# Convolution stage: the twelve shift transfers of an image shared between ScalarE's and SyncE's queue

## The chip, the cores and the metric

The kernel runs on one core of a Trainium2 chip. The metric is the device time of one execution in microseconds (us), median of several runs, lower is better. The engines are named as the profile names them: PE (TensorE, with PEld for its weight loads), DVE (VectorE), ACT (ScalarE), POOL (GpSimd) and SP (SyncE, which here only issues DMA transfers). SPq is the row of SP's issues in a timeline: the time that SP spends on issuing, not the transfer.

## What is computed

The reference is a block of three layers over eight images of 384 channels and 32x32 pixels: a convolution with local correlations, attention, and a feed-forward network, each with a residual. Only the first layer is touched.

```
norm = jnp.sqrt(jnp.sum(feature * feature, axis=1, keepdims=True))
feat_n = feature / jnp.maximum(norm, EPS)
feat_pad = jnp.pad(feat_n, ((0, 0), (0, 0), (PAD, PAD), (PAD, PAD)))
corr = jnp.stack([jnp.sum(feat_pad[:, :, r:h + r, cc:w + cc] * feat_n, axis=1) for r, cc in _offsets()], axis=1)
x = jnp.concatenate([feature, corr], axis=1)
out = jnp.einsum('bchw,oc->bohw', x, conv_w) + conv_b[None, :, None, None]
```

Here `feature` is the group-normed input, and `_offsets()` is a list of 28 shifts (four lines of seven through the centre). So each image gets 28 extra channels: the correlation of each pixel with 28 neighbours. A correlation with the neighbour at (-r, -c) is that with the neighbour at (r, c), moved by that shift. The kernel uses this: it computes 12 forward correlations and the one with itself, and gets the 12 backward ones by moving rows.

## The kernel before

The program runs three stages one after the other, `conv_stage`, `attention_stage` and `ffn_stage`, with a barrier of all engines between them. In `conv_stage` the eight images go through a software pipeline that is written out in full: every engine runs `step(s, p)` for s = -2 to 8, and each engine executes its own instructions strictly in the order of the code. Semaphores alone tie the engines together. In step s an image s+2 gets its statistics, image s+1 its unit features, image s its correlations, and image s-1 its convolution.

What matters for the change, by engine and in the order of one step s:

- PE: `correlate(0)` (L263, tile `a_gram`) for image s; `squared_norms` of image s+1 (L285, tile `a_stat`), which waits for POOL; `correlate(1)`; `average` of image s+2 (L253); `convolve(s - 1)`; the second `average`; and `select(s)` (L274), which puts the forward correlations into the PSUM tile `a_corr`. `convolve` runs six times one matmul with the correlations (L297, tile `a_conv` from `a_cs`) and nine with the features (L302). Its two PSUM banks are freed by DVE's evictions: the third of the six waits for the first eviction, and so on.
- ACT: square roots of the norms of image s+1 (L473, `a_nrm`, two halves), which wait for PE's L285; the high part of the unit features (L478); the scale (L483); the high part of the features (L488); the squares of image s+2 (L495); then, after `select(s)`, four copies of the correlations into rows 0 to 15 of the float16 tile `a_cs` (L501), and one copy of these rows to rows 64 to 79 (L505).
- DVE: `keep_shifts` of the first half (L363), `statistics` (L405, L408), `invert_norms` (L372 to L379, which wait for ACT's L473), `keep_shifts` of the second half, `within_groups`; then six evictions (L397) in turn with the six pieces of `unit_features` (L385, L391); `features` (L429); and last the low parts of the correlations (L459).
- SP: in step s a load of an image (L210), then the shifts of image s-1, then its three stores to `after_conv` (L240).

The shifts are twelve transfers from `a_cs` to itself, one for each forward shift. Each moves three rows (high part, low part, high part again) from rows n, n+32 and n+64 to rows 16+n, 48+n, 80+n, later by d = 32·dr + dc pixels. Rows 16 to 27 of each group are the backward correlations. SP begins when L505 and L459 are done, which is at the end of step s-1 of the other engines, so the transfers of image s-1 are issued while these engines run the first half of step s. PE waits for all twelve in `convolve`:

```
pe.wait_ge(shifted[p], 16 * NF * (i // 2 + 1))
```

Images s and s-1 use two different `a_cs` tiles and two different semaphores `shifted[0]`, `shifted[1]`; each transfer adds 16 to its image's semaphore.

In steps 1 to 5 all the work named above is there. In step 6 there is no image s+2, so the statistics and both averages fall away. In step 7 there is no image s+1 either: `correlate(0)` and `correlate(1)` follow each other and `convolve(6)` comes next. In step 8 there is nothing but `convolve(7)`, right behind `select(7)`.

Of the kernel before, what the change touches and what calls it, by code (L numbers as in the profile page):

```python
# [22 lines left out]
NPIX = 1024  # L23
P = 128
KC = C // P
ROW = 32
# [7 lines left out]
def wait(eng, sem, value):  # L34

    if isinstance(value, int) and value <= 0:
        return
    eng.wait_ge(sem, value)
# [35 lines left out]
def image_tile(dram, image, lo=0, n=NPIX):  # L74

    return dram[bass.ds(image, 1), :, lo:lo + n].rearrange("a (k p) n -> p (a k) n", p=P)
# [11 lines left out]
def forward_column(kind, dr):  # L88

    return kind + 1 if dr == 0 else (kind - 1) * dr  # L90


FORWARD = [(dr, forward_column(kind, dr)) for dr in range(PAD + 1) for kind in range(KINDS)]
NF = len(FORWARD)
# [4 lines left out]
BACK = NF + SELF  # L99
CB = 32  # L100


def conv_stage(nc, x_in, w_main, w_corr, group_mean, masks, selectors, corr_start, out, n_images):
# [19 lines left out]
    CHUNKS = P // CB  # L123
    CHUNK = NPIX // CHUNKS
    CHIGH = CHUNKS + 1
    ctx = ExitStack()
    with ctx:
        N = Names(nc, ctx, "a")
# [26 lines left out]
        cs = [N.sb(f"cs{p}", [3 * CB, NPIX], F16) for p in range(2)]  # L155
# [10 lines left out]
        shifted = [N.sem(f"shifted{p}") for p in range(2)]  # L166
# [21 lines left out]
        chi_ready = N.sem("chi_ready")  # L188
        clo_ready = N.sem("clo_ready")
# [4 lines left out]
        def real(i):  # L194
            return 0 <= i < n_images

        def half(h):
            return slice(h * BANK, (h + 1) * BANK)

        def steps(step):  # L200
            for s in range(-2, n_images + 1):
                step(s, s % 2)

        def dmas(i, n=1):
            return 16 * n * (i // NX + 1)

        @block.sync
        def _(sp):
            def load(i):
                sp.dma_start(x[i % NX][:, :, :], image_tile(x_in, i)).then_inc(x_loaded[i % NX], 16)  # L210

            load(0)
            for dst, src in ((gmean[:, :, :], group_mean), (mask[:, :, :], masks),
                             (sel[:, :, :], selectors), (cs[0][:, :], corr_start),
                             (cs[1][:, :], corr_start)):
                sp.dma_start(dst, src).then_inc(c_loaded, 16)
            load(1)
            sp.dma_start(stage_w[:, :].rearrange("p (k n) -> p k n", k=KC),
                         w_main.rearrange("(k p) n -> p k n", p=P)).then_inc(w_loaded, 16)
            sp.dma_start(stage_c[:, :], w_corr).then_inc(w_loaded, 16)  # L220
            load(2)

            def step(s, p):
                q = 1 - p
                if real(s) and real(s + 3):
                    if s + 3 >= NX:
                        sp.wait_ge(stored[(s + 3) % NX], dmas(s + 3 - NX, KC))
                    load(s + 3)
                if real(s - 1):

                    sp.wait_ge(chi_ready, CHIGH * s)
                    sp.wait_ge(clo_ready, CHUNKS * s)
                    for n, (dr, dc) in enumerate(FORWARD):
                        d = dr * ROW + dc
                        sp.dma_start(cs[q][BACK + n:BACK + n + 2 * CB + 1:CB, d:NPIX],
                                     cs[q][n:n + 2 * CB + 1:CB, 0:NPIX - d]).then_inc(shifted[q], 16)
                for j in range(KC if real(s - 1) else 0):

                    sp.wait_ge(evicted, EV * (s - 1) + HALVES * (j + 1))
                    sp.dma_start(image_tile(out, s - 1)[:, j:j + 1, :], x[(s - 1) % NX][:, j:j + 1, :]  # L240
                                 ).then_inc(stored[(s - 1) % NX], 16)

            steps(step)
            for i in range(n_images - NX, n_images):
                sp.wait_ge(stored[i % NX], dmas(i, KC))

        @block.tensor
        def _(pe):
# [58 lines left out]
            def step(s, p):  # L307
# [18 lines left out]
                if real(s):  # L326
                    wait(pe, chi_ready, CHIGH * s)
                    wait(pe, clo_ready, CHUNKS * s)
# [7 lines left out]
        def _(dve):  # L336
# [96 lines left out]
            def step(s, p):  # L433
# [21 lines left out]
                if real(s):  # L455
                    for c in range(CHUNKS):
                        at = slice(c * CHUNK, (c + 1) * CHUNK)
                        dve.wait_ge(chi_ready, CHIGH * s + c + 1)
                        nc.vector.tensor_tensor(cs[p][CB:CB + BACK, at], corr[c * CB:c * CB + BACK, 0:CHUNK],  # L459
# [5 lines left out]
        @block.scalar  # L465
        def _(act):
            def step(s, p):
                q = 1 - p
                if real(s + 1):
                    wait(act, fn_ready, KC * (s + 1))  # L470
                    for h in range(HALVES):
                        act.wait_ge(ssq_ready, 2 * (s + 1) + 1 + h)
                        nc.scalar.activation(nrm[:, half(h)], stat[:, half(h)], ACT.Sqrt  # L473
                                             ).then_inc(norm_ready, 1)
                    wait(act, gram_ready, 2 * (s + 1))
                    for k in range(KC):
                        act.wait_ge(fn_ready, KC * (s + 1) + k + 1)
                        nc.scalar.activation(fn[0][:, k, 0:NPIX], sq[:, k, :], ACT.Copy  # L478
                                             ).then_inc(fnhi_ready, 1)
                if real(s + 2):  # L480
                    act.wait_ge(gvar_ready, s + 3)
                    wait(act, f_ready, KC * (s + 2))
                    nc.scalar.activation(rs[:, :], stat[:, BANK:BANK + KC], ACT.Sqrt, bias=eps[:, 0:1]  # L483
                                         ).then_inc(gstd_ready, 1)
                if real(s + 1):
                    wait(act, conv_ready, EV * s)
                    for k in range(KC):
                        nc.scalar.activation(fs[q][0][:, k, :], f[q][:, k, :], ACT.Copy  # L488
                                             ).then_inc(fhi_ready, 1)
                if real(s + 2):  # L490
                    for k in range(KC):
                        act.wait_ge(f_ready, KC * (s + 2) + k + 1)
                        if real(s + 1):
                            act.wait_ge(fnlo_ready, KC * (s + 1) + k + 1)
                        nc.scalar.activation(sq[:, k, :], f[p][:, k, :], ACT.Square  # L495
                                             ).then_inc(squared, 1)
                if real(s):
                    act.wait_ge(corr_ready, s + 1)
                    wait(act, conv_ready, EV * (s - 1))
                    for c in range(CHUNKS):  # L500
                        nc.scalar.activation(cs[p][0:BACK, c * CHUNK:(c + 1) * CHUNK],  # L501
                                             corr[c * CB:c * CB + BACK, 0:CHUNK], ACT.Copy
                                             ).then_inc(chi_ready, 1)
                    act.wait_ge(chi_ready, CHIGH * s + CHUNKS)
                    nc.scalar.activation(cs[p][2 * CB:2 * CB + BACK, :], cs[p][0:BACK, :], ACT.Copy  # L505
                                         ).then_inc(chi_ready, 1)

            act.wait_ge(set_up, 4)
            act.wait_ge(c_loaded, CONSTANTS)
            steps(step)  # L510

        @block.gpsimd
# [1254 lines left out]
def program(nc, x, conv_main, conv_corr, group_mean, masks, selectors, corr_start,  # L1767
            w_q, w_k, w_v, w_o, b_o, identity, w_in, b_in, w_out, out):

    n_images = x.shape[0]  # L1770
    after_conv = nc.dram_tensor("after_conv", [n_images, C, NPIX], F32, kind="Internal").ap()
    after_attention = nc.dram_tensor("after_attention", [n_images, C, NPIX], F32,
                                     kind="Internal").ap()
    conv_stage(nc, x, conv_main, conv_corr, group_mean, masks, selectors, corr_start,
               after_conv, n_images)
    attention_stage(nc, after_conv, w_q, w_k, w_v, w_o, b_o, identity, after_attention, n_images)
    ffn_stage(nc, after_attention, w_in, b_in, w_out, out, n_images)
# [39 lines left out]
```

## Time and profile before

| what | us |
|---|---|
| median of three runs | 2773.77 |
| the three runs | 2774.14, 2773.77, 2768.93 |
| the profiled execution | 2769.23 |
| its span, first to last instruction | 2767.4 |

The profiled execution is one more execution, with 1.8 us around its span. All times of the trace count from the start of that span. A row of a timeline is a group of like instructions: start, time from the first's start to the last's end, engine, line, operation, what it writes and reads, how many, and in brackets how long the engine stood idle before it and what ended that.

### The profile page before, as it was taken

What the parts mean: (1) busy time and instruction counts of PE and PEld (TensorE: products, weight loads), DVE (VectorE), ACT (ScalarE), POOL (GpSimd) and SP (SyncE); (2) the same over time, 40 slices, a digit from 0 to 9 for tenths busy, and PEclk for the clock granted to TensorE, in tenths of its full rate; (3) what the DMA queues carried; (4) which work ended last, traced back from release to release, by engine and by line L of the source; (5) the groups of instructions that cost most, each with busy time, mean ns of one, the idle gap of its engine ahead of it and who ended that gap; (6) DMA issues with size and microseconds to landing.
All of it is one profiled execution on the core that took longest, in us unless ns stands there. A gap on an engine that the chain in (4) does not pass through costs nothing. (4 is left out here: it accounts for less than half of the span.)

```text
span 2767.4 us, 82708 instructions
## 1 busy us (share of the span) xinstructions
PE 2527.4 (91%) x35488; PEld 1314.1 (47%) x35488; DVE 1861.5 (67%) x2383; ACT 1542.6 (56%) x2626; POOL 1423.7 (51%) x1113
## 2 busy tenths in 40 slices
PE   4888567999999999999999999988499999999999
PEld 3555334554555555555555555544144444444444
DVE  6887258888898898898998888885333333333332
ACT  2433035667666676676676677777344444444443
POOL 2333165778878877887887786778210101111010
PEclk8888878999999999999999999999799999999999
DMA  3121232113113113113121121110301101010100
GB/s 140 64 95 49 88 96 69 56 33 107 36 39 104 35 46 101 33 34 101 33 92 48 37 82 43 41 48 3 114 24 29 40 23 45 23 45 23 34 34 23
DMA packets 67534, 152.95 MB, mean 55 GB/s; under 512 B 13313, under 2 KB 17342, under 8 KB 67198
## 3 DMA queue, kind: packets, MB, share of 16 engines
q1 hardware_dynamic: 67198, 148.05, 16.8%
q8 instruction: 262, 4.29, 0.6%
q14 instruction: 74, 0.61, 0.1%
HBM read 59.17 MB, written 37.75 MB: 35 GB/s over the span
## 5 line engine op out<-in xcount | busy, mean ns | idle before, releaser
L1382 POOL TENSOR_TENSOR b_pair<-b_ex 128x512 f32<-128x512 f32 x768 | 980.0, 1302 | 309.8 <-ACT b_ex L1254 309.1
L1254 ACT ACTIVATE b_ex<-b_st 128x512 f32<-128x512 f32 x1536 | 869.8, 598 | 380.8 <-PE b_st L915 346.4
L1089 DVE TENSOR_REDUCE b_mxp<-b_mx 128x4 f32<-128x2048 f32 x384 | 877.0, 2284 | 131.7 <-PE b_mx L931 128.8
L915 PE MATMUL b_st<-b_qst,b_kst 97*32 97x256 f16 (+2 forms) x10944 | 557.4, 277 | 24.5 <-DMA b_qst<-b_shift 9.0
L1638 DVE TENSOR_TENSOR c_gs<-c_g,c_gs 128x512 f16<-128x512 f32 x192 | 133.7, 696 | 481.4 <-ACT c_gs L1711 481.4
L1559 PE MATMUL c_hid<-c_z,c_wi 128*128 128x512 f16 x1728 | 406.3, 381 | 11.3 <-DVE c_z L1631 11.3
L915 PEld LDWEIGHTS b_st<-b_qst,b_kst 97*32 97x32 f16 (+2 forms) x10944 | 246.5, 95 | 332.7 <-ACT b_ex L1254 178.5
L948 PE MATMUL b_pv<-b_ex,b_v 128*32 128x256 f32 x6144 | 402.6, 381 | 1.6 <-ACT b_pvs L1262 1.2
L1574 PE MATMUL c_acc<-c_gs,c_wo 128*128 128x512 f16 x1728 | 404.0, 379 | 0.0
L1707 ACT ACTIVATE c_g<-c_hid,c_bias 128x512 f32<-128x512 f32 x192 | 131.4, 684 | 363.5 <-PE c_hid L1559 363.3
L1559 PEld LDWEIGHTS c_hid<-c_z,c_wi 128*128 128x128 f16 x1728 | 169.6, 98 | 228.3 <-issue 20.1
L1744 POOL TENSOR_TENSOR c_xs<-c_x 128x512 f32<-128x512 f32 x16 | 21.0, 1312 | 477.2 <-DMA c_x<-after_attention 474.9
L1574 PEld LDWEIGHTS c_acc<-c_gs,c_wo 128*128 128x128 f16 x1728 | 169.1, 98 | 203.9
L959 PE MATMUL b_pv<-b_pair,b_ones 128*32 128x256 f32 x3072 | 233.5, 379 | 1.5 <-POOL b_pair L1382 1.5
L948 PEld LDWEIGHTS b_pv<-b_ex,b_v 128*32 128x32 f32 x6144 | 177.4, 110 | 99.3 <-issue 16.7
L931 PE MATMUL b_mx<-b_kst,b_qst 32*128 32x512 f16 x1536 | 152.8, 388 | 42.6 <-DVE b_mxp L1089 38.7
L872 PE MATMUL b_pj<-b_z,b_wq 128*32 128x512 f16 x1620 | 116.5, 384 | 15.3 <-DVE b_z L1072 11.3
L931 PEld LDWEIGHTS b_mx<-b_kst,b_qst 32*128 32x128 f16 x1536 | 38.7, 91 | 188.7 <-issue 108.8
L898 PE MATMUL b_pj<-b_ao,b_wo 128*32 128x512 f16 x1728 | 121.3, 379 | 4.6 <-ACT b_ot L1274 4.6
L1711 ACT ACTIVATE c_gs<-c_g 128x512 f16<-128x512 f32 x192 | 120.9, 630 | 6.0
L959 PEld LDWEIGHTS b_pv<-b_pair,b_ones 128*32 128x32 f32 x3072 | 92.7, 110 | 58.2 <-POOL b_pair L1382 2.0
L872 PE MATMUL b_pj<-b_z,b_wk 128*32 128x512 f16 x1620 | 117.5, 380 | 2.8 <-DVE b_staged0q L1082 2.8
(169 smaller groups left out, 2738.7 us busy)
## 6 DMA issues: line engine op xcount, KB each, us to landing
a_x<-in_x SPq DMA_DIRECT2D x8, 1536.0 KB, 9.2
after_conv<-a_x SPq DMA_DIRECT2D x24, 512.0 KB, 2.6
b_xl<-after_conv SPq DMA_DIRECT2D x8, 1536.0 KB, 9.7
b_qst<-b_staged0q SPq DMA_DIRECT2D x192, 64.0 KB, 2.4
b_kst<-b_staged0k SPq DMA_DIRECT2D x192, 64.0 KB, 2.0
b_v<-b_vstaged SPq DMA_DIRECT2D x24, 512.0 KB, 3.5
b_xr<-after_conv SPq DMA_DIRECT2D x8, 1536.0 KB, 7.7
after_attention<-b_xr SPq DMA_DIRECT2D x8, 1536.0 KB, 5.9
```

Of the source, the lines that this page charges most:

```text
L872: last = nc.tensor.matmul(bank[c:c + HEAD, :], ws[kind][a][:, k, g * P + c:g * P + c + HEAD], z[b][:, k, part * BANK:(part + 1) * BANK], s ...
L915: last = nc.tensor.matmul(st[n % NST][c:c + tile, j * QUERIES:(j + 1) * QUERIES], kst[g][0:depth, s, kt * P + c:kt * P + c + tile], qst[g] ...
L931: last = nc.tensor.matmul(mx[:, s, :], qst[g][rows, s, q0 + t * P:q0 + (t + 1) * P], kst[g][rows, s, half * BANK:(half + 1) * BANK], start ...
L948: last = nc.tensor.matmul(pv[s * HEAD:(s + 1) * HEAD, 0:QUERIES], v[g][:, kt, s * HEAD:(s + 1) * HEAD], ex[u % 2][e][s][:, j * QUERIES:(j ...
L959: last = nc.tensor.matmul(pv[s * HEAD:(s + 1) * HEAD, QUERIES:BANK], ones[:, :], pair[u % 2][s][:, e * QUERIES:(e + 1) * QUERIES], start=F ...
L1089: nc.vector.reduce_max(mxp[x % 2][:, w // 2, :, w % 2], mx[:, :, :], AX_X).then_inc(mx_taken, 1)
L1254: nc.scalar.activation(ex[u % 2][e][s][:, :], st[n % NST][:, :], ACT.Exp, scale=SCALE).then_inc(exp_ready, 1)
L1382: nc.gpsimd.tensor_tensor(pair[u % 2][s][:, :], ex[u % 2][0][s][:, :], ex[u % 2][1][s][:, :], ALU.add).then_inc(pair_ready, 1)
L1559: last = nc.tensor.matmul(hid[m % NH][:, :], wi[a][:, k, m * P:(m + 1) * P], z[p][b][:, k, :], start=n == 0, stop=n == 8)
L1574: last = nc.tensor.matmul(acc[j][:, :], wo[a][:, m, j * P:(j + 1) * P], gs[m % NS][b][:, :], start=m == 0 and n == 0, stop=m == MC - 1 and ...
L1638: nc.vector.tensor_tensor(gs[m % NS][1][:, :], g[m % NG][:, :], gs[m % NS][0][:, :], ALU.subtract).then_inc(glo_ready, 1)
L1707: nc.scalar.activation(g[m % NG][:, :], hid[m % NH][:, :], ACT.Gelu, bias=bias[:, m:m + 1], scale=1.0 / WSCALE).then_inc(gelu_ready, 1)
```

## The change

The loop over the twelve shifts on SP is cut to the first six (`ON_SP = NF // 2`, NF is 12). The other six are written into ACT's program at the end of its step, with the same two waits and the same increments.

```diff
+    ON_SP = NF // 2
...
                     sp.wait_ge(chi_ready, CHIGH * s)
                     sp.wait_ge(clo_ready, CHUNKS * s)
-                    for n, (dr, dc) in enumerate(FORWARD):
+                    for n, (dr, dc) in enumerate(FORWARD[:ON_SP]):
...
                     act.wait_ge(chi_ready, CHIGH * s + CHUNKS)
                     nc.scalar.activation(cs[p][2 * CB:2 * CB + BACK, :], cs[p][0:BACK, :], ACT.Copy
                                          ).then_inc(chi_ready, 1)
+                    act.wait_ge(chi_ready, CHIGH * (s + 1))
+                    act.wait_ge(clo_ready, CHUNKS * (s + 1))
+                    for n, (dr, dc) in enumerate(FORWARD[ON_SP:], ON_SP):
+                        d = dr * ROW + dc
+                        nc.scalar.dma_start(cs[p][BACK + n:BACK + n + 2 * CB + 1:CB, d:NPIX],
+                                            cs[p][n:n + 2 * CB + 1:CB, 0:NPIX - d]).then_inc(shifted[p], 16)
```

On ACT the order from the end of a step to the beginning of the next was this (names are tiles, written one on the left; sizes are rows by elements):

```order
L501 ACTIVATE a_cs<-a_corr 16x256 x3
L505 ACTIVATE a_cs<-a_cs 16x1024 [waits a_chi_ready]
L473 ACTIVATE a_nrm<-a_stat 128x512 [waits a_ssq_ready,a_fn_ready]
L473 ACTIVATE a_nrm<-a_stat 128x512 [waits a_ssq_ready]
L478 ACTIVATE a_fn<-a_sq 128x1024 [waits a_fn_ready,a_gram_ready]
```

At the same place in the changed kernel, where every line number behind the new one is one or more higher (L473 is L474 there):

```order
L502 ACTIVATE a_cs<-a_corr 16x256 x3
L506 ACTIVATE a_cs<-a_cs 16x1024 [waits a_chi_ready]
L512 DMA a_cs<-a_cs 3x962 [waits a_clo_ready,a_chi_ready]
L512 DMA a_cs<-a_cs 3x960
L512 DMA a_cs<-a_cs 3x958
L512 DMA a_cs<-a_cs 3x931
L512 DMA a_cs<-a_cs 3x928
L512 DMA a_cs<-a_cs 3x925
L474 ACTIVATE a_nrm<-a_stat 128x512 [waits a_ssq_ready,a_fn_ready]
L474 ACTIVATE a_nrm<-a_stat 128x512 [waits a_ssq_ready]
L479 ACTIVATE a_fn<-a_sq 128x1024 [waits a_fn_ready,a_gram_ready]
```

Six issues now stand between the last copy of the correlations and the square roots of the next step. On SP the second half of an image's shifts, and the store behind them, stood like this:

```order
L235 DMA a_cs<-a_cs 3x991
L235 DMA a_cs<-a_cs 3x962
L235 DMA a_cs<-a_cs 3x960
L235 DMA a_cs<-a_cs 3x958
L235 DMA a_cs<-a_cs 3x931
L235 DMA a_cs<-a_cs 3x928
L235 DMA a_cs<-a_cs 3x925
L240 DMA after_conv<-a_x 128x1024 [waits a_evicted] x3
L210 DMA a_x<-in_x 128x3x1024 [waits a_stored0]
```

In the changed kernel the sixth shift is followed by the stores:

```order
L236 DMA a_cs<-a_cs 3x991
L241 DMA after_conv<-a_x 128x1024 [waits a_evicted] x3
L211 DMA a_x<-in_x 128x3x1024 [waits a_stored0]
```

The six shortest transfers have left SP's queue; nothing else in it moved. PE, DVE and POOL have the same instructions in the same order.

## Rows read from the trace of the kernel before

**Rows 1.** The page: span, and PE's busy time, share and instructions.

```profile
span 2767.4 us, 82708 instructions
PE 2527.4 (91%) x35488; PEld 1314.1 (47%) x35488; DVE 1861.5 (67%) x2383; ACT 1542.6 (56%) x2626; POOL 1423.7 (51%) x1113
```

**Rows 2.** PE's waits, convolution stage: line, releaser, us in total, times, longest.

```profile
PE a_conv L297 <- DMA a_cs<-a_cs: 18.9, 3, 12.3
```

**Rows 3.** Timeline of step 8, the last convolution.

```profile
309.60 1.05 ACT L505 ACTIVATE a_cs<-a_cs 16x1024 f16<-16x1024 f16 x1
310.68 8.21 SPq L235 DMA_DIRECT2D a_cs<-a_cs  x12
320.23 0.59 PE L297 MATMUL a_conv<-a_cs,a_wc 96*128 96x512 f16 x1 [12.30 <-DMA a_cs<-a_cs]
...
323.74 0.38 PE L297 MATMUL a_conv<-a_cs,a_wc 96*128 96x512 f16 x1
```

**Rows 4.** Timeline of step 7.

```profile
277.07 7.37 PE L263 MATMUL a_gram<-a_fn 128*128 128x32 f16 x288
...
280.72 8.21 SPq L235 DMA_DIRECT2D a_cs<-a_cs  x12
...
290.27 0.59 PE L297 MATMUL a_conv<-a_cs,a_wc 96*128 96x512 f16 x1 [5.83 <-DMA a_cs<-a_cs]
...
297.25 0.38 PE L297 MATMUL a_conv<-a_cs,a_wc 96*128 96x512 f16 x1
```

**Rows 5.** Timeline of step 6, from SP's shifts to the first eviction.

```profile
252.47 8.21 SPq L235 DMA_DIRECT2D a_cs<-a_cs  x12
...
256.02 0.60 ACT L473 ACTIVATE a_nrm<-a_stat 128x512 f32<-128x512 f32 x1 [3.58 <-PE a_stat L285]
...
256.65 0.71 DVE L372 STREAM_TRANSPOSE a_turned_nrm<-a_nrm 128x512 f32<-128x512 f32 x1 [2.18 <-ACT a_nrm L473]
...
257.43 3.84 PE L263 MATMUL a_gram<-a_fn 128*128 128x32 f16 x144
...
261.91 1.88 DVE L363 TENSOR_TENSOR a_picked<-a_gram,a_mask 128x512 f32<-128x512 f32 x3
...
262.02 0.38 PE L297 MATMUL a_conv<-a_cs,a_wc 96*128 96x512 f16 x1 [0.76 <-DMA a_cs<-a_cs]
...
264.18 0.38 PE L297 MATMUL a_conv<-a_cs,a_wc 96*128 96x512 f16 x1
264.38 0.69 DVE L397 SCALAR_TENSOR_TENSOR a_x<-a_conv,a_x 128x512 f32<-128x512 f32 x1 [0.59 <-PE a_conv L302]
...
264.99 1.22 DVE L385 TENSOR_TENSOR a_sq<-a_f,a_nrm 128x1024 f32<-128x1024 f32 x1
```

**Rows 6.** Timeline of step 1, from SP's shifts to the first eviction.

```profile
80.43 8.35 SPq L235 DMA_DIRECT2D a_cs<-a_cs  x12
...
83.98 0.60 ACT L473 ACTIVATE a_nrm<-a_stat 128x512 f32<-128x512 f32 x1 [3.58 <-PE a_stat L285]
...
86.34 0.66 DVE L372 STREAM_TRANSPOSE a_turned_nrm<-a_nrm 128x512 f32<-128x512 f32 x1
...
89.16 1.70 PE L253 MATMUL a_stat<-a_mv,a_gmean 128*128 128x1 f32 x14
...
90.72 0.45 PE L297 MATMUL a_conv<-a_cs,a_wc 96*128 96x512 f16 x1
...
94.77 0.69 DVE L397 SCALAR_TENSOR_TENSOR a_x<-a_conv,a_x 128x512 f32<-128x512 f32 x1 [0.95 <-PE a_conv L302]
```

**Rows 7.** SP's issues by line: ns min/median/max of one issue.

```profile
L235 SPq DMA_DIRECT2D a_cs<-a_cs x96: 639/640/825, 80.4 to 318.2; - x96
L240 SPq DMA_DIRECT2D after_conv<-a_x x24: 319/324/360, 97.6 to 335.5; - x24
```

**Rows 8.** Windows, step 7: busy of PE, PEld, DVE, ACT, POOL; PEclk, DMA share, GB/s.

```profile
285.50:290.24 4.74, 0.00 (x0) 0.00 (x0) 1.46 (x3) 0.00 (x0) 0.00 (x0) 0.50 0.03 8
290.24:295.50 5.26, 5.23 (x13) 1.96 (x14) 0.69 (x1) 0.00 (x0) 0.00 (x0) 0.50 0.01 3
```

## The prediction

> **What bounds the kernel now.** I began with the page and the waits. PE is busy for 91% of the span [rows 1], so a change off PE can only win what PE stands idle for, or lose what it makes PE wait. The list of PE's waits says how much of that belongs to the shift transfers: PE stood before the first matmul of a convolution three times, 18.9 us in all, the longest 12.3 us [rows 2]. Eight convolutions need the shifts; in the other five they had landed before PE came. So the question is where the three waits are and how many us of each are SP's issuing, and whether ACT can take six issues in the other steps unnoticed. For that I read the timelines of steps 8, 7, 6 and 1 (steps 2 to 5 repeat step 1 in pattern).
>
> Step 8 shows the whole chain with nothing beside it [rows 3]. ACT's last copy into `a_cs` ends at 309.60 + 1.05 = 310.65. SP issues from 310.68 for 8.21 us, to 318.89. PE starts at 320.23, having stood idle for 12.30. So 8.21 us of that idle time are twelve issues at 8.21 / 12 = 0.684 us each, and the tail from the last issue to PE's start is 320.23 - 318.89 = 1.34. In step 7, PE is through with `correlate` at 277.07 + 7.37 = 284.44 and waits 5.83 for the same issues, from 280.72 to 288.93, and the same 1.34 tail [rows 4]. In step 6 PE ends `correlate(1)` at 257.43 + 3.84 = 261.27 and waits 0.76 [rows 5]. In step 1 the issues end at 80.43 + 8.35 = 88.78, their landing is due 1.34 later at 90.12, and PE starts the convolution at 90.72 behind its own `average`, which began at 89.16 [rows 6]: no wait there.
>
> **The change, part by part.** *SP loses six issues per image.* If SP and ACT issue beside each other, six issues at 0.684 are 4.1 us, so the last of the twelve is out 8.21 - 4.1 = 4.1 us earlier, with the same tail. In step 8 all of it is PE's: 4.1 of 12.30. In step 7 it is too: 4.1 of 5.83, since 1.7 us of waiting remain. In step 6 only the 0.76 can be had; then PE is late by its own `correlate`. These three are in line: the convolution of step 6 ends earlier, ACT's L488 and `select(6)` wait for it, so step 7 begins 0.76 earlier, and what step 7 gains moves `select(7)` and all behind it. Behind step 8 come the last stores and the barrier, so the later stages begin earlier by the sum. SP's stores follow evictions and move with them.
>
> *How far two queues issue side by side.* No transfer is issued by ACT in this kernel, so no row shows it. Bounds: at best 4.1 per convolution, as above. At worst nothing, if an issue on one queue shuts out one on the other for all its length. Between them lies the row of the stores: an issue of 128 rows takes SP 0.32 us, one of three rows 0.64 [rows 7]. The making of the many pieces of a store fits into 0.32, so that of a three-row shift should not need more, and the rest of the 0.64 is the issuing engine's own. If 0.32 + 0.044 (the pause, 0.684 - 0.640) of each issue were shut to the other queue, twelve would take at least 4.4 and the gain be 3.8. I take 4.0, nearest the two rows, for steps 7 and 8 each.
>
> On this the Trainium skill has a rule that speaks against the change (Perfetto Trace Analysis, "DMA Instruction — HWDGE (DVE, Sync)"): one descriptor generator is shared by the two issuing sequencers, is locked for one of them while it generates, and the profiled span of an issue includes the wait for the lock. No row here shows how much of an issue is under that lock; the rival that follows from it stands below. On the other side, the skill (DMA: Bandwidth & Descriptors, "Issuing engines are not separate DMA queues") says that issuing from several engines saves the sequencer's time alone. Here that time is 8.21 of the 12.30 us that PE stood idle, by [rows 3].
>
> *ACT gets six issues per image,* between L505 and the square roots (L473) of the next step. In step 1 they start when SP's do, 80.43, and at 0.684 each last to 84.53. ACT had stood idle for 3.58 us before L473 at 83.98, so only 0.55 us sticks out [rows 6]. Queued behind are L473 and, for its result, DVE. DVE came to L372 at 86.34 without waiting; the late square root ends at 84.53 + 0.60 = 85.13. Cost 0, hidden by DVE's statistics. The cover goes when ACT's issues take longer: L473 must end by 86.34, and then DVE has another 0.95 before the first eviction at 94.77, where it waited for PE. In step 6 DVE has no statistics and waits 2.18 us for L473 [rows 5]: the 0.55 us make it late. DVE's part up to the first eviction was done at 261.91 + 1.88 = 263.79; now 264.3 at most. PE's first convolution ends 0.76 earlier, so the eviction could start at 264.38 - 0.76 = 263.62. It is at most 0.7 late; but PE needs that bank only for its third group, at 264.18 + 2.16 - 0.76 = 265.58, and the eviction ends at 265.0. Then DVE catches up, since its pair of eviction and unit features is 0.69 + 1.22 = 1.91 against PE's pitch of 264.18 - 262.02 = 2.16. Cost 0. In steps 7 and 8 ACT has nothing to do behind the issues.
>
> *PE's clock.* In step 7, while PE stood idle, its granted clock fell to 0.50 (1.2 of 2.4 GHz) and stayed there for 5 us after PE had resumed [rows 8]. Two groups took 297.25 - 290.27 = 6.98 instead of 2 x 2.16 = 4.32: 2.66 us lost. Behind the 0.76 us of idle time in step 6 there was no such loss [rows 5]. With some 1.8 us of idle time left, step 7 lies between these: 0 to 2.66 won. I take 1.3, the middle. In step 8 the first group took 323.74 - 320.23 = 3.51, 1.35 too many [rows 3]; some 8 us of idle time remain, so I take no change there, with 1.3 either way for the range.
>
> **Sum.** 0.76 + 4.0 + 4.0 + 1.3 = 10.1 us. By the profiled execution: 2769.23 - 10.1 = 2759.1. The runs before are in two groups 5 us apart, 2774.14 and 2773.77 against 2768.93 and the profiled 2769.23. The mean of the four is 2771.5, and I take that as the base for a median of new runs: 2761.4.
>
> **The rivals.**
> *One issue at a time (slower).* If the whole of an issue shuts out the other queue, the twelve still need 8.21 and PE gains nothing, but ACT is held as long as SP was. In step 1 ACT is free at 88.78, L473 ends at 89.38, DVE is 3.04 late, 2.09 after its slack of 0.95. The first eviction ends at 94.77 + 2.09 + 0.69 = 97.55. PE's second group starts 0.2 before that eviction (264.18 and 264.38 in [rows 5]), so the third was due at 94.77 - 0.20 + 2.16 = 96.73: PE loses 0.8, five times. In step 6 L473 ends at 261.28, 4.63 later than DVE took it up. The evictions then start near 268.4 and follow each other by 1.91; the sixth group needs the fourth, done at 268.4 + 3 x 1.91 + 0.69 = 274.8, against 262.02 + 5 x 2.16 = 272.8: 2.0 lost. Sum 6 us: 2775.3 by the profiled execution. It decides from about 1.2 us per issue on ACT, where these losses outgrow what steps 7 and 8 still win. For it: no row excludes it, since none shows two issuers at once. Against it: the stores' 0.32. By the skill's rule above, this is the case if the lock is held for nearly the whole of an issue. 10%.
> *Partly in each other's way, or ACT simply slower at it,* about 1.0 us per issue: the last is out after 6.0, a gain of 2.2 in steps 7 and 8. In steps 1 to 5 DVE is 0.7 late at L473, within its 0.95. In step 6 it is 2.4 late, which leaves 0.2 of the 0.76. Sum 4.6 without the clock: 2764.6 by the profiled execution, inside what can be told from no change. 18%.
> *The transfers themselves are the bound, not the issues,* so that earlier issues only lengthen the tail. Against it: while the twelve were out the DMA engines were busy for 3% and moved 8 GB/s [rows 8]. No change but for 0.76, 2768.5. 4%.
>
> **Numbers.** The forecast, a gain of 7 to 13 us, has 68%. The low end: from the lower group of runs the most that the bounds give, 0.76 + 4.1 + 4.1 + 2.66 + 1.35 = 13, is 2756. The high end reaches into the second rival, from the higher group of runs: 2774 - 3 = 2771. What lies outside, the slower rival, no change, and the weak half of the second from the higher runs, is about 2 in 10. A change under 0.2% (5.5 us) can hardly be told from none. Faster by more: the forecast and some of the second rival, 0.72; within 0.2%: 0.20; slower: 0.08, the first rival where it is fully so.
>
> **What would show it.** In the trace after, SP's row of shifts should be x6 and some 4 us long, with a like row on ACT's queue that starts within 0.2 us of it, issues of 0.6 to 0.75 us each. PE should wait about 8.3 us in step 8, about 1.8 in step 7, not in step 6. ACT's L474 in step 1 should come 0.5 us later against the issues of that step, and DVE's transpose behind it not at all. Steps 1 to 5 should keep their lengths, and the attention stage start about 10 us earlier. I am wrong if issues on the two queues stretch to 1 us or more while both are active, or alternate; then ACT's idle time before L474 is gone, DVE waits for it in steps 1 to 5, and the waits of PE stay near 12 and 6.

## The result and the profile after

| | before | after |
|---|---|---|
| median of nine runs each, us | 2770.23 | 2762.89 |
| profiled execution, us | 2769.23 | 2760.56 |
| its span, us | 2767.4 | 2758.6 |

The ratio of after to before is 0.9974 (95% interval 0.9964 to 0.9983): by it 7.2 us faster, 4.7 to 10.0. One of the nine executions after, 2880.31 us at a mean granted clock of 0.876 (0.960 to 0.965 in the others), was a slow one, which counts in the median and not in the ratio. The two profiled executions differ by 8.7 us. Forecast were 10.1 us less and a median of 2761.4.

The page after has one new line: ACT's queue (q10) moved 0.27 MB, 288 packets of what SP's queue moved before.

```profile
span 2758.6 us, 82716 instructions
...
q10 hardware_dynamic: 288, 0.27, 0.0%
```

PE's waits in the convolution stage (columns as in [rows 2]), after:

```profile
PE a_conv L298 <- DMA a_cs<-a_cs: 11.2, 2, 8.8
...
PE a_conv L298 <- DVE a_x L398: 0.4, 1, 0.4
```

Of the three waits for the shifts (18.9 us in [rows 2]), the one in step 6 is gone, the other two are shorter, and a small one for an eviction is new. The timeline of step 8 after, against [rows 3]:

```profile
304.21 1.05 ACT L506 ACTIVATE a_cs<-a_cs 16x1024 f16<-16x1024 f16 x1
305.29 4.11 SPq L236 DMA_DIRECT2D a_cs<-a_cs  x6
305.29 4.42 ACTq L512 DMA_DIRECT2D a_cs<-a_cs  x6
311.30 0.58 PE L298 MATMUL a_conv<-a_cs,a_wc 96*128 96x512 f16 x1 [8.77 <-DMA a_cs<-a_cs]
...
314.90 0.38 PE L298 MATMUL a_conv<-a_cs,a_wc 96*128 96x512 f16 x1
```

Both queues start at once. SP's six take 4.11 us, as long as six of the twelve did before (half of 8.21); ACT's take 4.42 and end last, at 309.71. PE starts 1.59 later and has waited 8.77 instead of 12.30: 3.53 won. Step 7, against [rows 4]:

```profile
274.85 7.56 PE L264 MATMUL a_gram<-a_fn 128*128 128x32 f16 x288
...
278.50 4.66 SPq L236 DMA_DIRECT2D a_cs<-a_cs  x6
278.50 4.29 ACTq L512 DMA_DIRECT2D a_cs<-a_cs  x6
...
284.81 0.59 PE L298 MATMUL a_conv<-a_cs,a_wc 96*128 96x512 f16 x1 [2.40 <-DMA a_cs<-a_cs]
...
291.85 0.38 PE L298 MATMUL a_conv<-a_cs,a_wc 96*128 96x512 f16 x1
```

The wait is 2.40 instead of 5.83. Here SP's six are the longer ones: 4.66 us, with single issues of 0.70 to 0.79 where most took 0.64 before. The first two groups still take 291.85 - 284.81 = 7.04 us, as the 6.98 before: in this execution the shorter idle time did not keep the clock up. Windows of step 7 and of the first two groups of step 1 (columns as in [rows 8]):

```profile
90.53:94.85 4.32, 4.32 (x23) 1.95 (x23) 4.25 (x11) 0.00 (x0) 0.00 (x0) 1.00 0.00 0
282.41:284.81 2.40, 0.01 (x1) 0.04 (x2) 2.22 (x4) 0.00 (x0) 0.00 (x0) 0.74 0.04 12
284.85:290.00 5.15, 5.15 (x13) 1.84 (x14) 0.91 (x2) 0.00 (x0) 0.00 (x0) 0.50 0.01 3
```

In step 7 the granted clock (third number from the end) falls during the 2.40 us and stays at 0.50 behind them, as in [rows 8]. In step 1 it is 1.00. Step 6, against [rows 5]:

```profile
250.59 4.50 ACTq L512 DMA_DIRECT2D a_cs<-a_cs  x6
251.88 6.30 POOL L535 TENSOR_TENSOR a_fs<-a_f,a_fs 128x1024 f16<-128x1024 f32 x3
...
255.20 1.20 ACT L474 ACTIVATE a_nrm<-a_stat 128x512 f32<-128x512 f32 x2 [4.64 <-issue]
...
255.83 0.71 DVE L373 STREAM_TRANSPOSE a_turned_nrm<-a_nrm 128x512 f32<-128x512 f32 x1 [3.24 <-ACT a_nrm L474]
256.58 1.64 DVE L375 TENSOR_SCALAR a_inv_col<-a_turned_nrm 128x16 f32<-128x16 f32 x1
...
263.38 0.67 DVE L398 SCALAR_TENSOR_TENSOR a_x<-a_conv,a_x 128x512 f32<-128x512 f32 x1
...
264.11 0.39 PE L298 MATMUL a_conv<-a_cs,a_wc 96*128 96x512 f16 x1 [0.38 <-DVE a_x L398]
```

ACT is held until 255.09, and DVE waits 3.24 for its square root (2.18 before). DVE is then later still, because an operation on 16 columns (L375) lasts 1.64 us (0.59 before, as L374); PE waits 0.38 for the first eviction. Step 1, against [rows 6]:

```profile
80.36 4.83 ACTq L512 DMA_DIRECT2D a_cs<-a_cs  x6
...
85.29 1.08 ACT L474 ACTIVATE a_nrm<-a_stat 128x512 f32<-128x512 f32 x2 [4.97 <-issue]
...
86.26 0.66 DVE L373 STREAM_TRANSPOSE a_turned_nrm<-a_nrm 128x512 f32<-128x512 f32 x1
...
90.53 0.38 PE L298 MATMUL a_conv<-a_cs,a_wc 96*128 96x512 f16 x1
...
92.69 0.38 PE L298 MATMUL a_conv<-a_cs,a_wc 96*128 96x512 f16 x1
```

ACT's square roots start 1.4 us later against the issues than before, and DVE still comes to L373 without waiting: the cover held. PE's first group took 2.16 us here, at the full clock by the window above. In the kernel before it took 3.85, with a mean granted clock of 0.56 (columns as in [rows 8]):

```profile
90.72:94.57 3.85, 3.85 (x13) 1.42 (x13) 3.03 (x9) 0.00 (x0) 0.00 (x0) 0.56 0.02 4
```

The length of each step, from its first shift's issue to that of the next step (for step 8 to the first load of the attention stage), is the difference of such rows' starts. All of the runs told of below stand here:

| step | 1 | 2 | 3 | 4 | 5 | 6 | 7 | 8 | sum |
|---|---|---|---|---|---|---|---|---|---|
| before | 35.12 | 33.37 | 35.11 | 33.36 | 35.08 | 28.25 | 29.96 | 27.88 | 258.13 |
| after | 33.32 | 33.37 | 35.10 | 33.37 | 35.08 | 27.91 | 26.79 | 24.45 | 249.39 |
| after, again | 33.39 | 35.10 | 33.36 | 35.08 | 33.35 | 27.90 | 25.56 | 25.47 | 249.21 |
| all on ACT | 36.82 | 37.92 | 37.87 | 35.43 | 36.28 | 30.46 | 29.31 | 29.23 | 273.32 |
| nine and three | 35.11 | 33.39 | 35.10 | 33.36 | 35.09 | 27.35 | 27.75 | 26.71 | 253.86 |
| last two images only | 33.36 | 36.74 | 35.14 | 33.38 | 35.12 | 28.26 | 26.99 | 24.39 | 253.38 |
| the same, timed | 33.34 | 33.38 | 35.11 | 33.36 | 35.08 | 28.27 | 26.89 | 25.98 | 251.41 |
| features first, SP | 34.09 | 34.09 | 34.10 | 34.10 | 34.10 | 28.09 | 23.98 | 25.61 | 248.16 |
| features first, both | 35.81 | 34.05 | 34.04 | 34.06 | 34.06 | 28.07 | 22.06 | 21.06 | 243.21 |
| POOL held, too early | 35.14 | 36.75 | 35.14 | 33.39 | 35.13 | 27.91 | 26.93 | 24.55 | 254.94 |
| POOL held | 35.54 | 35.53 | 37.22 | 35.53 | 35.54 | 28.20 | 24.09 | 25.48 | 257.13 |

From step 1 on the stage is 8.74 us shorter after: 0.34 + 3.17 + 3.43 = 6.94 in steps 6 to 8, and 1.80 in step 1. The rest of the program is as long as it was (2428.84 and 2428.86 us from that load to the end of the span).

### The profile page after: what moved, and what is told of

Read it like the earlier page. It is cut to its first block and busy times, and to the rows that moved or that the text cites. A ratio compares the mean times of both kernels' runs of the same rounds, so it can differ in the third digit from the quotient of the medians.

```text
span 2758.6 us, 82716 instructions
## 1 busy us (share of the span) xinstructions
PE 2527.0 (92%) x35488; PEld 1315.1 (48%) x35488; DVE 1858.9 (67%) x2383; ACT 1542.9 (56%) x2626; POOL 1424.9 (52%) x1113
## 3 DMA queue, kind: packets, MB, share of 16 engines
q8 instruction: 262, 4.29, 0.6%
## 5 line engine op out<-in xcount | busy, mean ns | idle before, releaser
L1566 PE MATMUL c_hid<-c_z,c_wi 128*128 128x512 f16 x1728 | 406.4, 381 | 11.3 <-DVE c_z L1638 11.3
```

What stands on the lines that cost most here:

```text
L1566: last = nc.tensor.matmul(hid[m % NH][:, :], wi[a][:, k, m * P:(m + 1) * P], z[p][b][:, k, :], start=n == 0, stop=n == 8)
```

## The experiments

The theory: the gain is issue time that lay open in steps 6 to 8, and the two queues issue side by side. The rivals: the queues hold each other up; or something in steps 1 to 5 gave the gain.

**All on ACT.** What an issue on ACT costs by itself, and what the cover in steps 1 to 6 is worth.

```diff
-    ON_SP = NF // 2
+    ON_SP = 0
```

> All twelve shifts are issued by ScalarE, none by SyncE. It prices ScalarE's issue alone and what it costs to hold ScalarE for the whole length. Theory A (an issue on ScalarE costs about 0.70 us by its own nature, 0.70 being what it took beside SyncE): the twelve take 8.7 to 8.9 us, mean of one 0.69 to 0.71. Theory B (0.70 was 0.64 plus waiting for the other queue): 0.64 each, 8.2 us. By either, steps 7 and 8 wait as the kernel before did or up to 0.7 us longer (about 6 and 12.5 us), VectorE waits for the square roots in steps 1 to 6, TensorE loses about 0.8 us in each of steps 1 to 5 and about 2 us in step 6: 5 to 8 us slower than before in all. If ScalarE's being held costs nothing even then, the steps 1 to 5 keep their 33.4 or 35.1 us.

One execution: 2789.67 us beside 2770.07 of the kernel before. ACT's issues (ns min/median/max of one), alone here and beside SP's in the changed kernel:

```profile
L512 ACTq DMA_DIRECT2D a_cs<-a_cs x96: 672/682/1274, 81.8 to 333.7; - x96
```

```profile
L512 ACTq DMA_DIRECT2D a_cs<-a_cs x48: 672/704/1274, 80.4 to 309.0; - x48
```

In the median an issue costs ACT 0.682 alone and 0.704 beside SP. From step 2 on twelve take 8.52 to 8.56, which is between the two theories and nearer to A's 8.7 than to B's 8.2: most of the difference to SP's 0.640 is ACT's own, and 0.02 of it comes with the other queue. SP's median is 0.641 after and 0.640 in [rows 7], but in step 7 (in both executions of the changed kernel) SP's six were longer by 4.66 - 4.11 = 0.55 together, while ACT's took 4.29, nearly as alone (4.25 for six). In step 7 of the kernel before, SP's twelve had taken the usual 8.21. So the two queues hold each other up a little, now one and now the other. Steps 7 and 8 waited 6.17 and 12.63, as expected. Step 2 shows what the hold costs:

```profile
118.63 8.56 ACTq L512 DMA_DIRECT2D a_cs<-a_cs  x12
...
127.30 1.09 ACT L474 ACTIVATE a_nrm<-a_stat 128x512 f32<-128x512 f32 x2 [8.69 <-issue]
127.93 0.71 DVE L373 STREAM_TRANSPOSE a_turned_nrm<-a_nrm 128x512 f32<-128x512 f32 x1 [3.30 <-ACT a_nrm L474]
...
128.53 2.70 PE L254 MATMUL a_stat<-a_mv,a_gmean 128*128 128x1 f32 x14 [1.02 <-ACT a_nrm L474]
...
131.09 0.59 PE L298 MATMUL a_conv<-a_cs,a_wc 96*128 96x512 f16 x1
...
135.31 0.63 PE L298 MATMUL a_conv<-a_cs,a_wc 96*128 96x512 f16 x1
```

With ACT held, DVE waits 3.30 and PE 1.02 for the square roots. That is the slower rival's cause, ACT held, but at another place and a little dearer: the rival had PE lose 0.8 a step at the third group, behind DVE's late evictions, and here PE loses 5.8 us in the five steps at `average`, which waits for the square root itself. The stage lost 15.2 us, where 5 to 8 were expected. In step 2, for one, PE's first group then took 4.22 us at the low granted clock, where it took 2.16 in the kernel before, so a stretch of idle time cost more than its length. Step 6 lost 2.2; about 2 was expected.

**Nine and three.** `ON_SP = 9`.

> Nine shifts on SyncE, three on ScalarE. If the gain is issue time that no longer stands in one queue, it goes with the number taken from SyncE: three times 0.684 = 2.05 us, so TensorE waits about 10.3 us in step 8 and 3.8 in step 7 (before 12.30 and 5.83; with six and six 8.77 and 2.40). If the two queues hold each other up while both issue, SyncE's first three issues are longer than its last six and the gain is smaller, 1.0 to 1.5 us. ScalarE is free after 2.2 us, so the square root of step 1 starts when TensorE's result is there, as before.

```profile
PE a_conv L298 <- DMA a_cs<-a_cs: 14.2, 2, 10.3
```

Step 8 waits 10.26, step 7 the other 3.92: 2.04 and 1.91 won for three issues taken from SP, 2.05 expected. The gain goes with the number of issues, at SP's price of one. In step 6 ACT is free early, and it is 27.35 us long, 0.56 shorter than with six and six. One execution: 2762.35.

**Last two images only, and the changed kernel again.** The six go to ACT only where `s >= n_images - 2`; SP issues all twelve of the other images.

```diff
-                    for n, (dr, dc) in enumerate(FORWARD[:ON_SP]):
+                    for n, (dr, dc) in enumerate(FORWARD[:ON_SP] if s > n_images - 2 else FORWARD):
...
+                if real(s) and s >= n_images - 2:
                     act.wait_ge(chi_ready, CHIGH * (s + 1))
```

> The shifts are shared six and six only for the last two images, whose convolutions wait for them; SyncE issues all twelve of the other six. Theory A (the whole gain lies in the issue time exposed in steps 6, 7 and 8): steps 7 and 8 are 26.8 and 24.5 us long as in the changed kernel (before 29.96 and 27.88), step 6 is 28.2 as before, steps 1 to 5 are 33.4 or 35.1 us. Rival (taking issues from SyncE in steps 1 to 5 also shortened step 1, which was 33.3 us after and 35.1 before): step 1 is 35.1 here. If step 1 or another of the first five is 33.4 where it was 35.1, while its convolution ran at the full granted clock, the clock made that difference and not the change.

> The changed kernel once more, for a second trace. Steps 6, 7 and 8 should be 27.9, 26.8 and 24.5 us again, within 0.3 us, if these come from the change. The first five may each be 33.4 or 35.1 us, in another pattern, if the granted clock in the first group of the convolution decides them; 33.3 for step 1 a second time, with 35.1 in other steps, would leave open that the change does it.

One execution of the first: 2769.22, as slow as before (2770.07), although steps 7 and 8 are 6.46 us shorter. The table says where that went: step 2 is 36.74. Its convolution:

```profile
125.91 0.59 PE L298 MATMUL a_conv<-a_cs,a_wc 96*128 96x512 f16 x1
...
130.13 0.63 PE L298 MATMUL a_conv<-a_cs,a_wc 96*128 96x512 f16 x1
...
133.22 0.38 PE L298 MATMUL a_conv<-a_cs,a_wc 96*128 96x512 f16 x1
```

Two groups took 7.31 us instead of 4.32. `average`, ahead of them, began as long after the step's first issue as before (8.70 us, 8.66 before), but was slow itself (2.06, 1.70 before); a window of the two groups shows the granted clock at 0.50:

```profile
126.00:130.00 4.00, 4.00 (x11) 1.38 (x10) 2.62 (x8) 0.00 (x0) 0.00 (x0) 0.50 0.00 0
```

The attention stage was also 3 us longer (1621.5 us from its first load to that of the last stage; 1618.4 before, 1614.9 with nine and three). In the second execution of the changed kernel (2761.83) the short and the long steps among the first five stand in another order, and step 1 is 33.39 again; but it is 33.36 too where SP issues all twelve in it, and 35.14 in a run below where six and six are shared (POOL held, too early). So step 1's 1.80 us is the clock's and not the change's.

Steps 7 and 8 of that second execution were expected at 26.8 and 24.5 within 0.3, and this missed: they are 25.56 and 25.47. PE's waits there are 2.60 and 8.72, nearly as in the first execution. It is the first two groups that differ: 5.81 us in step 7 (7.04 in the first) and 6.84 in step 8 (5.76). Step 7:

```profile
286.88 0.59 PE L298 MATMUL a_conv<-a_cs,a_wc 96*128 96x512 f16 x1 [2.60 <-DMA a_cs<-a_cs]
286.88:292.69 5.81, 5.80 (x20) 2.35 (x21) 1.12 (x2) 0.00 (x0) 0.00 (x0) 0.74 0.01 3
```

So behind nearly the same idle time the clock's part of a step moves by over 1 us from one execution to the next; the sum of the two steps stayed (51.24 and 51.03). One execution can't tell 6 us in this kernel, so the first was timed:

> The kernel that shares only the last two images, timed, since its one execution had steps 7 and 8 shorter by 6.5 us and yet ended with the kernel before. Theory A (the gain is that of steps 7 and 8, and the rest of that execution was the clock's chance in step 2 and the attention stage): 6 to 7 us faster than before in the median, ratio 0.9975 to 0.998, like the changed kernel within 1 us. Rival (sharing in steps 1 to 5 is where the gain is): no faster than before, ratio 0.9995 or more.

Median 2765.07 against 2769.47; ratio 0.9983 (0.9974 to 0.9991), 4.7 us faster, 2.5 to 7.2. By the medians, sharing two images gives most of the gain. The rival (0.9995 or more) is out. The 6 to 7 us expected lie inside the interval. Of what the median lacks, the trace shows 0.58 us: ACT's first issue, 1.55 us long, here falls into step 7, where ACT's six take 5.34 us and PE waits 2.98 instead of 2.40. The rest isn't explained.

**Features first.** The same wait, attacked from PE's side: the nine feature matmuls of the first two groups come ahead of the wait, the matmul with the correlations last in each group. Once with SP issuing all twelve, once with six and six.

```diff
-                pe.wait_ge(shifted[p], 16 * NF * (i // 2 + 1))
+                from_features(0)
+                from_features(1)
+                pe.wait_ge(shifted[p], 16 * NF * (i // 2 + 1))
                 for n in range(EV):
...
+                    if n > 1:
+                        from_features(n)
+                    from_correlations(n)
```

> All twelve shifts on SyncE as before; in the convolution TensorE does the nine feature matmuls of the first two groups before it waits for the shifts, and in every group the matmul with the correlations comes last. The same wait is filled by work and not shortened. If the exposed landing of the shifts is all that the change works on, this should win much the same: in step 8 the 18 feature matmuls (3.9 us at the full clock) go into the 12.3 us of idle time, in step 7 as much into 5.8, in step 6 the 0.76. Sum 8 to 9 us of 2770, ratio about 0.997, as the changed kernel. TensorE's wait in step 8 is then about 8.4 us, in step 7 about 2. Rival (the change's gain came from SyncE's or ScalarE's time in steps 1 to 5): under 3 us.

> The same order of matmuls, with the shifts shared six and six. The two edits work on the same wait. Steps 7 and 8 waited 2.4 and 8.8 us with the sharing alone; 3.9 us of matmuls hide all of the first and leave about 4.9 us of the second. Without an idle stretch in step 7 the granted clock should stay at full speed there, which cost 2.7 us before. Expected against the kernel before: 0.8 + 8.5 + 7.4, some 16 us, ratio about 0.994. If the two gains don't add (the wait moves to ScalarE's copies or to VectorE's evictions), 9 to 11 us.

With SP alone: 2761.87, ratio 0.9971 (0.9961 to 0.9981), 8 us faster. With both: 2752.23, ratio 0.9938 (0.9926 to 0.9950), 17 us faster. Step 8 of the first:

```profile
300.34 4.06 PE L300 MATMUL a_conv<-a_fs,a_wm 128*128 128x512 f16 x18
...
312.51 1.03 PE L306 MATMUL a_conv<-a_cs,a_wc 96*128 96x512 f16 x2 [8.12 <-DMA a_cs<-a_cs]
```

Steps 7 and 8 of the second:

```profile
285.71 4.04 PE L301 MATMUL a_conv<-a_fs,a_wm 128*128 128x512 f16 x18
...
289.59 0.60 PE L307 MATMUL a_conv<-a_cs,a_wc 96*128 96x512 f16 x2
...
301.38 4.06 PE L301 MATMUL a_conv<-a_fs,a_wm 128*128 128x512 f16 x18
...
310.02 0.61 PE L307 MATMUL a_conv<-a_cs,a_wc 96*128 96x512 f16 x2 [4.58 <-DMA a_cs<-a_cs]
```

PE fills 4 us of each wait. With SP alone step 7 is 5.98 us shorter than before and step 8 2.27, although 4.1 and 4.2 us of waiting are gone: most of that difference is the clock's. With both edits step 7 has none left, its 18 matmuls run at the full clock, and the two steps are 8.1 us shorter than after the change alone. In step 8 the two edits add because the exposed stretch was longer than both together; in step 7 the 2.40 us left were less than PE's 4, and nearly all the rest of what it won there is the clock's. The reordering has a price, too: both PSUM banks now fill up together, and in every convolution PE then waits up to 0.6 us for the first eviction (4.4 us over the eight with SP alone). So step 6 won 0.16 and 0.18 us, not the 0.76 expected. This kernel is faster than both of the case.

**POOL held.** Why was DVE's L375 so long in step 6? POOL's three subtractions there start at 251.88 and take 6.30, 2.1 each, so the last ends at 258.18; L375 ends at 258.22. This run holds POOL back until DVE has inverted the norms. The first hold counted one image too low:

> The changed kernel, with GpSimd's three subtractions of each step held back until VectorE has inverted the norms of that step. Theory (in step 6 VectorE's 16-column operation at L375 lasted 1.64 us because it could end only when GpSimd's running subtraction ended, and that is what made VectorE late for the first eviction and cost TensorE 0.38 us): with GpSimd idle at that time L375 takes 0.17 us in steps 1 to 6 (0.59 to 1.64 for the first of a step before), the first eviction of step 6 comes about 1.4 us earlier, TensorE doesn't wait for it, and step 6 is 27.5 us or a little less (27.9 with the change, 28.25 before). Rival (ScalarE's late square root alone made VectorE late): L375 as long as before or the wait of 0.3 to 0.4 us for the eviction still there, step 6 at 27.9. Steps 1 to 5, where VectorE was early enough, don't change but for the clock.

POOL's subtractions in step 1 still began 1.3 us behind SP's first issue, and L375 of step 6 was 1.64 again; nothing was tested. The second hold:

```diff
                 if real(s + 1):
+                    if real(s + 2):
+                        pool.wait_ge(clamped, INVERSE * (2 * (s + 2) + 2))
                     for k in range(KC):
```

> The hold of the run before let GpSimd go a step too early (its subtractions still ran beside the inversion), so it tested nothing. Here GpSimd's three subtractions for image i wait until the norms of image i+1 are inverted. Theory (VectorE's 16-column operation at L375 can end only when GpSimd's running subtraction ends, and that made VectorE late for the first eviction of step 6): L375 takes about 0.17 us for both halves in steps 1 to 6 (the first half 1.0 in step 1 and 1.64 in step 6 with the change), the eviction of step 6 comes about 1.4 us earlier against the issues of that step, TensorE doesn't wait for it, step 6 is about 27.5 us (27.9 with the change). Rival (ScalarE's late square root alone did it): L375 as long as before, TensorE still waits 0.3 to 0.4 us. The whole time may differ by 5 us either way by the clock's chance in steps 1 to 5 and the attention stage, so it is the rows of step 6 that count.

DVE's L375 over the whole program (ns min/median/max), then step 6, with POOL held:

```profile
L375 DVE TENSOR_SCALAR a_inv_col<-a_turned_nrm x16: 174/175/179, 35.0 to 270.0; 128x16 f32<-128x16 f32 x16
```

```profile
271.30 7.29 POOL L537 TENSOR_TENSOR a_fs<-a_f,a_fs 128x1024 f16<-128x1024 f32 x3 [7.78 <-DVE a_nrm L380]
...
273.51 0.68 DVE L398 SCALAR_TENSOR_TENSOR a_x<-a_conv,a_x 128x512 f32<-128x512 f32 x1
274.11 2.48 DVE L386 TENSOR_TENSOR a_sq<-a_f,a_nrm 128x1024 f32<-128x1024 f32 x1
...
280.33 0.39 PE L298 MATMUL a_conv<-a_cs,a_wc 96*128 96x512 f16 x1 [0.71 <-DVE a_x L398]
```

With POOL idle beside it L375 takes 0.175 each time, and the first eviction comes 273.51 - 262.19 = 11.3 us behind the step's first issue, 12.8 with the change. The difference is what L375 became shorter, 1.46 us. DVE still waits 3.23 us for the square root, and PE doesn't wait for that eviction any more: ACT's delay alone did not make PE wait there. The expected 27.5 for the step was missed (28.20): POOL's work now lies beside L386, which lasts 2.48 instead of 1.21 (the next one 2.55), and PE waits 0.71 two groups later. So the wait moved to another place. In steps 2 to 4 it grew: PE waits 2.0 to 2.4 us for an eviction in each. The one execution took 2771.64.

This run shows something of step 7, too. PE waited 2.62 us for the shifts there, and then its first two groups ran at the full clock:

```profile
296.73 0.38 PE L298 MATMUL a_conv<-a_cs,a_wc 96*128 96x512 f16 x1 [2.62 <-DMA a_cs<-a_cs]
296.73:301.05 4.32, 4.32 (x20) 1.95 (x21) 1.13 (x2) 0.00 (x0) 0.00 (x0) 1.00 0.01 4
```

## Why the prediction was right, and where its terms were off

- **The place of the gain** was right: the open issue time of steps 6, 7 and 8, 6.94 us of the stage's 8.74. Sharing the last two images alone and nine and three both bear it out.
- **Side by side:** 4.0 was taken for steps 7 and 8 each; PE's waits shrank by 3.43 and 3.53. Two sizes were off. ACT's six go at 4.42 / 6 = 0.74, not at SP's 0.684; and the tail from the last issue to PE's start is 1.59 and 1.65 where both queues end within 0.4 us of each other, 1.34 where one ends last (1.35 with nine and three in step 8). In step 8 that is 8.21 - 4.42 - 0.25 = 3.54. In step 7 SP's six, 4.66, are what ends last: 8.21 - 4.66 - 0.31 = 3.24; the other 0.19 of the 3.43 is PE coming later from `correlate`. No row before showed ACT's price. The rule of one descriptor generator locked for each issue, which the prediction took from the Trainium skill (Perfetto Trace Analysis, "DMA Instruction — HWDGE (DVE, Sync)"), would have made the issues longer by the wait for the lock. The runs show ACT's longer by 0.02 us in the median, and SP's in step 7 by 0.09 in the mean and 0.15 at most. Whether it is that lock isn't shown. As the two queues can take turns, the runs bound what one issue shuts to the other: all twelve were out after 4.42 us in step 8, so it is at most 4.42 / 12 = 0.37 us of each, and not the whole 0.68.
- **ACT's cover in steps 1 to 5** held, with less left than worked out. ACT's six took 4.83 in step 1, not 4.1, as the first issue on its queue lasts 1.27; the square root ended at 85.29 + 0.60 = 85.89 and DVE came at 86.26.
- **Step 6, "cost 0":** this step missed. ACT's six took 4.50, so that DVE waited 1.06 longer and not 0.55; and from there DVE ran into POOL's next subtraction in L375, whose length the prediction didn't look at. PE waited 0.38 there, and the step gave 0.34 of its 0.76. With POOL held back PE did not wait at that group.
- **The clock in step 7:** this term missed, and so did the thought behind it. 1.3 was taken, the middle of 0 and 2.66, as if the length of the idle time set the loss. In the profiled execution it was 0 (7.04 us for the two groups behind 2.40 us of idle time). But it was 1.2 in the second execution (5.81 behind 2.60) and the whole 2.66 with POOL held (4.32 behind 2.62). So the term differs from execution to execution, and that one measured near 1.3 would have been luck. "Steps 1 to 5 should keep their lengths" left out the same chance: step 1 was 1.80 shorter.
- **The rivals' sums for step 6** looked at the wrong group. One issue at a time was priced at the sixth, 2.0 lost. By the same numbers the first eviction ends at 268.4 + 0.69 = 269.1, and the third group, due at 264.18 + 2.16 = 266.3, needs it: 2.8. PE has no pause behind it in which to make that up. With all on ACT PE did wait at the third group, 1.72. By the same reading the second rival's step 6 wins nothing: its first eviction would end at 263.8 + 2.4 + 0.7 = 266.9, and the third group was due at 265.6.
- **The sum** of 10.1 was 3.2 too high against the 6.94 us of steps 6 to 8: 1.3 by the clock, 0.4 by step 6, 1.0 by the issues, and the rest by PE's matmuls, which were a little slower. The trace comes nearer, 8.7, by luck: step 1 had the clock's 1.80 on its side. The 7.2 us of the timed runs are about the terms without the clock, 0.34 + 3.43 + 3.53 = 7.3; that the clock's part evens out over the runs isn't shown. The predicted 2761.4 lies only 1.5 below the median after because the base of 2771.5 was 1.3 above what nine runs of before gave (2770.23), and its range holds the time.

## What to carry to other kernels

Small transfers like these are priced by their issue (8.21 us for twelve, and 1.34 behind the last): before sharing them over queues, find the steps where the last issue is on the path, since in the other steps the sharing won nothing here and held an engine. The same wait may be filled by reordering the waiting engine's own work, and the two gains added here. In a kernel whose steps jump by 1.8 to 3.4 us with the granted clock, a single execution can't judge an edit of 6 us; a table of step lengths, with the waits beside it, shows what the edit itself did.

## What the runs showed of the hardware

- DVE's 16-column operation on float32 data takes 0.175 us, and with POOL subtracting beside it up to 1.64, ending 0.04 behind POOL's instruction. The Trainium skill (SBUF — State Buffer, "SBUF: two separate sides") describes such a thing: DVE and POOL share a pair of ports as an exclusive lock, which a POOL operation holds for its whole instruction, and so does a DVE operation in a two-port mode or with two inputs in SBUF. The traces agree: with POOL held, L386 ends 1.08 us behind POOL's second subtraction (276.60 and 275.52), and POOL's third, which began beside L386, lasts 3.11 us instead of 2.1. Not every DVE operation is stretched: the transpose just ahead of L375 took 0.71 us beside POOL as without it. Where POOL was held back, the stretched ones were L386 and two 3-column operations of `within_groups` (medians 1.77 and 2.05 us, 0.16 in the changed kernel).
- The first issue on ACT's queue took 1.27 us (1.55 where it first came in step 7), later ones 0.67 to 0.72 alone and up to 0.81 beside SP's.
- PE's granted clock in the first groups of a convolution differs from step to step and from execution to execution of one kernel: steps of 33.4, 35.1 and 36.7 us with the same work ahead of them. Behind idle stretches of 2.40, 2.60 and 2.62 us in step 7 the first two groups took 7.04, 5.81 and 4.32 us. What sets which of them comes is left open.
